# One table fewer, two bias products fewer, and the last weighted sum on another engine in a graph RK4 kernel

**Profile.** One profiled execution on the slowest core, in us unless ns is written; L12 is line 12 of the kernel. 1 busy time (PEld: TensorE's weight loads), 2 busy tenths in 40 slices (PEclk: granted clock), 3 DMA queues, 4 the chain that ended last, 5 costly groups with the idle time before them and its releaser, 6 DMA issues. The chain is left out here.

```text
span 5913.4 us, 115712 instructions
## 1 busy us (share of the span) xinstructions
PE 4323.6 (73%) x26353; PEld 3727.2 (63%) x26353; DVE 3605.3 (61%) x10823; ACT 2917.6 (49%) x10502; POOL 3976.2 (67%) x4436
## 2 busy tenths in 40 slices
PE   5777777888888888888875656567666766655676
PEld 5777766777778887787874555345435544544465
DVE  5455544666666666666655555349738945995355
ACT  3444544556666666666645533355554544333422
POOL 4787887777776666666655555567657756775566
PEclk8888888999999999999988766799999988888977
DMA  2333333333333333333325222344455544554422
GB/s 77 110 104 110 106 111 107 111 112 108 113 112 111 112 116 114 116 118 116 115 87 127 68 76 77 108 142 130 123 157 154 165 142 147 153 157 137 129 74 67
DMA packets 577661, 683.14 MB, mean 116 GB/s; under 512 B 66856, under 2 KB 439867, under 8 KB 577430
## 3 DMA queue, kind: packets, MB, share of 16 engines
q1 hardware_dynamic: 516438, 537.87, 26.8%
q0 software_dynamic: 61120, 144.14, 10.4%
HBM read 254.30 MB, written 428.31 MB: 115 GB/s over the span
## 5 line engine op out<-in xcount | busy, mean ns | idle before, releaser
L1245 PE MATMUL AB<-GA,SM 128*128 128x256 f32 (+1 forms) x2000 | 672.5, 423 | 446.6 <-DMA GA<-table_w,idx 185.3
L1250 PE MATMUL AB<-CR,M 128*128 128x256 f32 (+1 forms) x2000 | 687.4, 429 | 391.0 <-ACT CR L1328 383.5
L721 DVE TENSOR_TENSOR LO<-TB,HI 128x512 fp32r<-128x512 f32 x800 | 552.0, 690 | 677.8 <-ACT HI L657 675.4
L657 ACT CAST HI<-TB 128x512 fp32r<-128x512 f32 x800 | 468.1, 585 | 967.2 <-PE TB L136 965.6
L1172 POOL DMA_INDIRECT GA<-table_w,idx x600 | 606.4, 1011 | 346.0 <-POOL idx L1169 243.6
L672 ACT ACTIVATE square<-U 128x256 f32<-128x256 f32 x1600 | 652.8, 411 | 315.6 <-DVE U L738 303.3
L1245 PEld LDWEIGHTS AB<-GA,SM 128*128 128x128 f32 x2000 | 388.8, 221 | 588.9 <-ACT CR L1328 195.5
L1250 PEld LDWEIGHTS AB<-CR,M 128*128 128x128 f32 x2000 | 368.0, 214 | 596.0 <-ACT CR L1328 568.0
L129 PE MATMUL MB<-nw_hi,LO 128*128 128x256 f32 x2400 | 687.9, 287 | 0.0
L129 PE MATMUL MB<-nw_lo,HI 128*128 128x256 f32 x2400 | 687.2, 286 | 0.0
L129 PE MATMUL MB<-nw_hi,HI 128*128 128x256 f32 x2400 | 683.7, 285 | 0.0
(11 more groups left out here) (296 smaller groups left out, 13842.8 us busy)
## 6 DMA issues: line engine op xcount, KB each, us to landing
table_w<-WO SPq DMA_DIRECT2D x400, 256.0 KB, 2.0
table_w<-ZT SPq DMA_DIRECT2D x300, 256.0 KB
B<-table_w SPq DMA_DIRECT2D x300, 256.0 KB, 4.4
table_w<-WE SPq DMA_DIRECT2D x200, 256.0 KB, 2.0
table_ws<-WS SPq DMA_DIRECT2D x200, 256.0 KB, 2.0
table_x<-xt SPq DMA_DIRECT2D x200, 132.0 KB, 1.8
table_sx<-XS SPq DMA_DIRECT2D x200, 132.0 KB, 1.7
xt<-in_x_dram SPq DMA_DIRECT2D x200, 128.0 KB, 2.2
```

What stands on the lines that cost most here:

```text
L657: nc.scalar.copy(HI[l][:, :, :, :], turn(k)[:, :].rearrange("p (b g r) -> p b g r", b=KB, g=G)).then_inc(high[l], 1)
L721: nc.vector.tensor_tensor(LO[l][:, :, :, :], turn(k)[:, :].rearrange("p (b g r) -> p b g r", b=KB, g=G), HI[l][:, :, :, :].bitcast(fp32), ...
L1245: nc.tensor.matmul(AB[v % 2][:, g, 0:w], SM[v % 2][:, g, :], GA[v][:, g, 0:w], start=True, stop=False)
L1250: nc.tensor.matmul(AB[p][:, g, 0:w], M0[p][:, g, :], CR[1 - g][:, 0:w], start=False, stop=True).then_inc(summed, 1)
```

**Old kernel.**

| quantity | value |
|---|---|
| time, median of three runs | 5919.45 us (5910.58 to 5928.4) |
| profiled execution, own time | 5915.01 us |
| its span in the trace | 5913.4 us |
| busy share PE / DVE / ACT / POOL | 73% / 61% / 49% / 67% |
| granted TensorE clock, mean | 0.888 of full speed |
| POOL L833, one scaled vector, 128x512 | 1044 ns, 400 times `WE` and 400 times `WO` |
| DVE L738, one `U`, 128x512 | 683 ns |
| SP, store of `XS` into the second x table | 200 issues of 132 KB |
| SP, load of `xt` | 200 issues, 2.2 us to landing |
| POOL L1172, one gather from the first x table | 100 times, from 3134.0 to 3299.3 us |
| POOL L1172, one gather from the second x table | 100 times, from 3325.1 to 3719.5 us |

**Computes.**

```python
def gcn(x, W, b):                 # deg counts incoming edges plus one
    h = x @ W
    agg = segment_sum(h[src] * (dinv[src] * dinv[dst])[:, None], dst, N)
    return agg + (dinv * dinv)[:, None] * h + b
def f(z):
    return gcn(l2norm(gcn(z, Wf1, bf1)), Wf2, bf2) + z
y  = l2norm(gcn(x, W1, b1))       # 128 -> 256 features
k1 = f(y); k2 = f(y + 0.5 * k1); k3 = f(y + 0.5 * k2); k4 = f(y + k3)
y  = y + (k1 + 2 * k2 + 2 * k3 + k4) / 6
out = layernorm(x + gcn(y, W2, b2))
```

**Change tried.** The second x table goes: the inverse norm `S0` is written into a spare column of `xt` and stored with x, and in round 1 of the edge part the matrix of equal destinations `SM` is multiplied by that gathered column. `xt` is kept until step 5 and takes the place of `XK`; the constant `kb_bc` enters through the bias product of step 5. Of the three products with `bias_d` one stays; POOL adds the other two to `U1` as vectors. The last scaled vector and its sum into `WS` become one DVE operation for each half, after the reciprocal.

```diff
-                    if s == 0:
-                        wait_apart(sp, x_in[l], count(n, 16, 16))
-                        store(tables["x"], n, l, xt[:, l], t0_out, 2, 0)
...
+                        wait_apart(sp, s_done[l], count(n, 10, 2))
+                        store(tables["x"], n, l, xt[:, l], t0_out, 1, 0)
...
+                def following(i, k):
+                    s, l, n = slot(i, k)
+                    if s == 5:
...
+                            wait_apart(sp, res_done[l], count(n, 2, 1))
+                            sp.dma_start(xt[:, l, :, 0:D], by_row(x, after, l)).then_inc(x_in[l], 16)
...
                 def position(i, k):
-                    inputs(i, k)
+                    following(i, k - 2)
                     results(i, k - 3)
...
-                        nc.tensor.matmul(MB[l][:, :], ones_of[s - 2][:, :], bias_d[:, :, :].rearrange(flat), start=s == 2, stop=False,
-                                         skip_group_check=s > 2)
+                        if s == 2:
+                            nc.tensor.matmul(MB[l][:, :], ones_r[:, :], bias_d[:, :, :].rearrange(flat), start=True, stop=False)
...
+                        if s > 2:
+                            dve.wait_ge(moved[l], count(n, 2, s - 2))
...
-                    nc.vector.reciprocal((S if s else S0)[l][:, :], clamped[l][:, :]).then_inc(s_done[l], 1)
+                    nc.vector.reciprocal(S[l][:, :] if s else S0[l], clamped[l][:, :]).then_inc(s_done[l], 1)
+                    if s == 4:
...
+                        for g in range(G):
+                            ins = nc.vector.scalar_tensor_tensor(out=WS[l][:, g, :], in0=U[l][:, g, :], scalar=S[l][:, g:g + 1],
+                                                                 in1=WS[l][:, g, :], op0=ALU.mult, op1=ALU.add)
...
-                        nc.gpsimd.tensor_tensor(XS[l][:, :, :], xt[:, l], S0[l][:, :].unsqueeze(2).to_broadcast([P, G, XW]),
-                                                ALU.mult).then_inc(xs_done[l], 1)
-                    elif s < 5:
+                    if 1 <= s < 4:
...
-                        nc.gpsimd.tensor_tensor(XK[l][:, :, :], xt[:, l, :, 0:D], kb_bc[:, :, :].to_broadcast([P, G, D]),
-                                                ALU.add).then_inc(xs_done[l], 1)
...
+                    if 2 <= s < 4:
+                        nc.gpsimd.tensor_tensor(U1[l][:, :, :], U1[l][:, :, :], move_bc[s - 2][:, :, :].to_broadcast([P, G, H]),
+                                                ALU.add).then_inc(moved[l], 1)
...
-                    elif s == 4:
-                        pool.wait_ge(w_done[l], count(n, 4, 4))
-                        pool.wait_ge(ws_done[l], count(n, 3, 2))
-                        nc.gpsimd.tensor_tensor(WS[l][:, :, :], WS[l][:, :, :], WE[l][:, :, :], ALU.add).then_inc(ws_done[l], 1)
...
-                dve.sem_inc(prepared, 1)
+                dve.wait_ge(zt_in[0], 16)
+                dve.wait_ge(zt_in[1], 16)
+                nc.vector.memset(ZT[:, :, D + 1:D + 2], 1.0).then_inc(prepared, 1)
+                dve.wait_ge(prepared, 5)
...
+                        if s == 1:
+                            rounds = s * len(range(r, UNITS, RING))
+                            dve.wait_ge(src_in[r], (u - r) * (32 // RING) + (rounds + 1) * 32)
...
+                                ins = nc.vector.tensor_scalar(SM[p][:, g, :], seg_row, seg_of, GA[r][:, g, D + 1:D + 2],
+                                                              ALU.is_equal, ALU.mult)
```

More of the change, by code:

```diff
@@ L71, in bass_gnn_rk4_resnorm @@
     C_BF2 = 10.25 / 6.0
-    W_OF = {"x": XW, "sx": XW, "w1": H, "w2": H, "w3": H, "ws": H}
-    tables = {name: nc.dram_tensor(f"table_{name}", (T_ROWS - (E_PAD if w < H else 0), w), fp32).ap() for name, w in W_OF.items()}
+    W_OF = {"x": XW, "w1": H, "w2": H, "w3": H, "ws": H}
+    tables = {name: nc.dram_tensor(f"table_{name}", (T_ROWS, w), fp32).ap() for name, w in W_OF.items()}
     node_row = nc.dram_tensor("node_row", (N_PAD, 1), i32).ap()
@@ L153, in bass_gnn_rk4_resnorm @@
         bias_d = sb("bias_d", [P, G, H], fp32r, dense)
-        bias_p = sb("bias_p", [P, G, 2, D], fp32r, dense)
-        ones_of = [sb(f"ones_of{n}", [P, P], fp32r, dense) for n in range(3)]
+        bias_p = sb("bias_p", [P, 2, G, D], fp32r, dense)
+        ones_r = sb("ones_r", [P, P], fp32r, dense)
+        move_bc = [sb(f"move_bc{n}", [P, 1, H], fp32, dense) for n in range(2)]
         nw1 = [sb(f"nw1_{p}", [P, KB, H], fp32r, dense) for p in ("hi", "lo")]
@@ L176, in bass_gnn_rk4_resnorm @@
             mask = sb("mask", [P, 1], fp32, c)
-            masked = sb("masked", [P, 4, G, H], fp32, c)
+            masked = sb("masked", [P, 5, G, H], fp32, c)
             dsti = sb("dsti", [ET, 3, P], i32, c)
@@ L317, in _ @@
                 step(nc.vector.tensor_tensor(mask[:, :], ident[:, 0:1], ident[:, 32:33], ALU.add))
-                for n in range(3):
-                    step(nc.vector.tensor_scalar(ones_of[n][:, :], mask[:, :].to_broadcast([P, P]), float(1 << n), None,
-                                                 ALU.mult))
+                step(nc.vector.tensor_copy(ones_r[:, :], mask[:, :].to_broadcast([P, P])))
                 dve.wait_ge(w_flipped, 1)
@@ L341, in _ @@
                 step(nc.vector.tensor_tensor(prod[:, 2, :], e_bc[:, :], bf1_bc[:, :], ALU.subtract))
+                step(nc.vector.tensor_scalar(move_bc[0][:, 0, :], prod[:, 2, :], 2.0 / 7.0, None, ALU.mult))
+                step(nc.vector.tensor_scalar(move_bc[1][:, 0, :], prod[:, 2, :], 6.0 / 11.0 - 2.0 / 7.0, None, ALU.mult))
                 for of, (hi, lo) in ((raw_w1[:, :], w1), (prod[:, 0, :], a1w), (prod[:, 1, 0:D], gw),
@@ L348, in _ @@
                     step(nc.vector.tensor_tensor(lo, of, hi.bitcast(fp32), ALU.subtract))
-                for n, (of, to) in enumerate(((b1_bc, bias_y), (g1_bc, bias_r), (prod[:, 2, :], bias_d), (h_bc, bias_p))):
-                    w = D if n == 3 else H
+                for n, (of, to) in enumerate(((b1_bc, bias_y), (g1_bc, bias_r), (prod[:, 2, :], bias_d), (kb_bc[:, 0, :], bias_p),
+                                               (h_bc, bias_p))):
+                    w = D if n >= 3 else H
                     for g in range(G):
-                        to_g = to[:, 1, g, :] if n == 3 else to[:, g, :]
+                        to_g = to[:, n - 3, g, :] if n >= 3 else to[:, g, :]
                         m_g = masked[:, n, g, 0:w]
@@ L402, in bass_gnn_rk4_resnorm @@
             xt = sb("xt", [P, LANES, G, XW], fp32, c)
-            XS = [sb(f"XS{l}", [P, G, XW], fp32, c) for l in range(LANES)]
-            XK = [sb(f"XK{l}", [P, G, D], fp32, c) for l in range(LANES)]
             XH = [sb(f"XH{l}", [P, G, P], fp32r, c) for l in range(LANES)]
@@ L419, in bass_gnn_rk4_resnorm @@
             clamped = [sb(f"clamped{l}", [P, G], fp32, c) for l in range(LANES)]
-            S0 = [sb(f"S0_{l}", [P, G], fp32, c) for l in range(LANES)]
+            S0 = [xt[:, l, :, D + 1] for l in range(LANES)]
             S = [sb(f"S{l}", [P, G], fp32, c) for l in range(LANES)]
@@ L457, in bass_gnn_rk4_resnorm @@
             y_done = lane_sems("y_done")
-            xs_done = lane_sems("xs_done")
+            moved = lane_sems("moved")
             w_done = lane_sems("w_done")
@@ L535, in results @@
                     if s == 0:
[L536 to L543, removed]
+                        wait_apart(sp, s_done[l], count(n, 10, 2))
+                        store(tables["x"], n, l, xt[:, l], t0_out, 1, 0)
                     elif s in (1, 3):
-                        wait_apart(sp, w_done[l], count(n, 4, s))
+                        wait_apart(sp, w_done[l], count(n, 3, s))
                         store(tables["w1" if s == 1 else "w3"], n, l, WO[l][:, :, :], wo_out, 2, s // 2)
                     elif s == 2:
-                        wait_apart(sp, w_done[l], count(n, 4, s))
+                        wait_apart(sp, w_done[l], count(n, 3, s))
                         store(tables["w2"], n, l, WE[l][:, :, :], we_out, 2, 0)
@@ L552, in results @@
                         store(tables["ws"], n, l, WS[l][:, :, :], we_out, 2, 1)
+                def following(i, k):
+                    if slot(i, k) is None:
+                        return
+                    s, l, n = slot(i, k)
+                    if s == 5:
+                        after = (n[0], n[1] + 1) if not isinstance(n[0], int) else (n[0] + 1, 0)
+                        if not isinstance(n[0], int) or after[0] < ITERS:
+                            wait_apart(sp, t0_out[l], count(n, 16, 16))
+                            wait_apart(sp, res_done[l], count(n, 2, 1))
+                            sp.dma_start(xt[:, l, :, 0:D], by_row(x, after, l)).then_inc(x_in[l], 16)
                 def outputs(i, k):
@@ L571, in _ @@
                 for l in range(LANES):
-                    sp.wait_ge(t0_out[l], 32 * ITERS)
+                    sp.wait_ge(t0_out[l], 16 * ITERS)
```

(91 more changed lines are left out.)

**After the run.** The kernel now needs 4.6% more time.

The changed kernel takes 6193.09 us (median of four runs, 6189.02 to 6199.75); the kernel before took 5923.08 us beside it. The ratio is 1.046, 95% interval 1.044 to 1.048: 270 us slower, where 164 us faster was forecast. The profiled execution spans 6186.7 us.

The account below looks back on a forecast made before the run. It took POOL (81% busy) to set the early dense passes and PE (87%) the last; 5919 less 200 us (60 + 50 + 90) plus 20 given back made about 5740, cautiously 5755 us, range 5620 to 5890.

Parts of the forecast that it names:

- POOL's work: Dense part: POOL's removed operations minus two new adds over U1 give 1.1 to 1.6 us less a lane, 5.5 to 8 a pass.
- its gain in the first ten passes: Dense part, first ten passes, where POOL sets the pace: 6 us a pass less, 60 us in all.
- the 90 us expected from the last twenty passes: Dense part, last twenty passes, where PE sets the pace and waits for WS: 4 to 5 us a pass less.
- PE's two products: Dense part: PE loses two products of 512 columns per lane, some 0.25 us each, 2.4 us a pass.
- The rival named, a late reload of `xt`: Reload after step 5's residual: late SP or DVE stalls 200 lane tiles 2 to 3 us, about 6100 us; slower 0.12.
- the sum of 5740 us: Whole kernel: 5919 less 200 us from the dense part plus 20 given back, about 5740 us.
- The edge part: Round 0 starts only when all of ZT has landed, perhaps 15 us given back; round 1's earlier gather wait costs nothing.

**Why the prediction was wrong.**

The main cause of the measured outcome, 270 us slower, is the pair of adds that replaced two bias products: two operations of POOL for each lane, 1278 ns each and 511 us in all, in the slots of steps 2 and 3. The kernels with parts of the change show it; a pass is given for the first stretch (180 to 800 us, POOL also sets up rows) and the last (2100 to 2800 us):

| kernel | time, us | pass, first stretch | pass, last stretch |
|---|---|---|---|
| before | 5923 | 92.6 us | 68.2 us |
| second table gone, `xt` kept longer | 5922 | 88.5 us | 68.8 us |
| the same, last sum on DVE | 5826 | 82.0 us | 68.1 us |
| changed: the same, adds on POOL | 6193 | 89.4 us | 78.5 us |
| before, with the adds alone | 6216 | 98.4 us | 75.1 us |
| changed, last sum back on POOL | 6210 | 96.2 us | 75.0 us |

The adds cost 367 us with the last sum on DVE and 290 us in the kernel before.

- **POOL's work was netted over a pass.** The prediction added up what POOL loses (0.63, 0.74, 1.04 and 1.27 us a lane) and gains (two adds of 1.05 to 1.28), found 1.1 to 1.6 us less a lane, and booked that as a gain. The sizes were right: POOL is busy 252 us less. The step that failed is that a microsecond of POOL was taken to be worth the same in every step. What was removed lies in steps 0 and 4, what was added in steps 2 and 3, where POOL already had a scaled vector and a sum. Such a slot now takes POOL 3.5 us against 2.3 us that a slot has, up to three of them in a row, and the next scaled vector, on which PE's transposes wait, queues behind. PE's waits for those vectors went from 9 to 94 us in 800 us. With one POOL sum of step 2 left out and the adds kept the kernel took 5962 us, 231 us less for 252 us of POOL.
- **What was removed paid early and was lost again.** The prediction counted the relief of POOL by `XS` and `XK`, 1.37 us a lane, as part of its gain in the first ten passes. With only the second table gone a pass there is 4.1 us shorter, but none is gained in the last stretch, and the first gather waits 23 us longer (see the edge part, below): 5922 us in all, no difference.
- **The sum on DVE gained, but not where it was forecast.** It is worth 96 us with the products in place (5922 against 5826 us). PE's wait for `WS` did fall from 79 to 9 us in 800 us. But the 90 us expected from the last twenty passes did not come: a pass of the last stretch took 68.1 us with this sum on DVE, 68.8 without. PE's wait for `XL` rose from 13 to 50 us in its place. The traces show why, as a reading: DVE does the new sum ahead of `shift`, ACT's output `Y` waits for that (36 us, before 3), and ACT splits the next x only after `Y`; with the sum back on POOL both waits are short again (3 and 11 us). The gain came in the early passes, 82.0 us each instead of 88.5. With the adds in place the sum on DVE is worth only 16 us: 7 us a pass gained in the first stretch, 3.5 lost in the last.
- **PE's two products.** 2.4 us a pass was booked as a gain, at 0.25 us each. In the kernel before such a product holds up PE's next instruction by 0.24 to 0.34 us, mostly 0.32 (2500 to 2600 us), so the size was about right. With the adds alone in the kernel before PE has these products less too and the time still rises by 290 us; what they save by themselves was not measured.
- **The rival named, a late reload of `xt`, was wrong as well.** It put 2 to 3 us of stall on each of 200 lane tiles, which on the sum of 5740 us gives 6140 to 6340, not the 6100 named. Between 2000 and 2800 us the changed kernel shows no wait of PE for that load, and between 200 and 900 us 5.8 us. The outcome it described, slower, came by another way.
- **The edge part** was forecast to give back 15 us because its round 0 waits for all of `ZT`. That term was right in kind and too small: from ACT's last output of the dense part to the first gather it is 47 us instead of 23, with a wait of 31.7 us for the load of `ZT`. From the gather to the end it is 2776 us, before 2779.

What stays open: how much of the loss is TensorE's clock, which was not varied on its own. With the adds alone in the kernel before it was granted 0.98 in the last stretch, where before it was 0.99, and a pass is 6.9 us longer all the same; in the changed kernel, at 0.96, it is 10.3 us longer. Nor was the wait for `XL` removed by itself.

**What to carry to other kernels.**

When lanes are interleaved at different steps, an engine's work is counted by slot, not by pass: add up each engine's operations in each step, look where slots of the same step come in a row, and compare with the time of a slot. An engine at 50% busy can still set the pace in such a run and be idle between runs. Here 511 us of new POOL work in steps 2 and 3 cost 290 to 367 us, while some 460 us of POOL work taken out of step 4 and put on DVE were worth 96 us without those adds and 16 us with them. Before moving work to an engine with spare time, look at which of its gaps the work can really use: these adds had to be done between two steps of one lane, and issuing them and the sums two slots later brought back only 53 us. And read a small difference by stretch: twice here it was a gain and a loss that cancelled.

**What the hardware showed.**

A small VectorE operation can be held for as long as a GpSimd operation lasts. The `tensor_scalar` on a 128x2 tile took 0.17 us as a rule, and 1.25 us when it started while POOL was in an add. DVE's timeline of the changed kernel, then POOL's:

```profile
2508.22 1.25 DVE L793 TENSOR_SCALAR var<-mv 128x2 f32<-128x2 f32 x1
...
2512.23 0.17 DVE L793 TENSOR_SCALAR var<-mv 128x2 f32<-128x2 f32 x1
```

```profile
2508.17 1.28 POOL L843 TENSOR_TENSOR U<-U,move_bc 128x512 f32<-128x512 f32 x1
```

It ends at 2509.47, the add at 2509.45. From 1865 to 3290 us the trace has this 38 times: 19 times the operation starts 0.04 to 0.07 us into an add and takes 1.24 to 1.27 us, 19 times it starts 0.44 to 0.47 us into a scaled vector of 1.04 us and takes 0.61 to 0.63 us. The Trainium skill, "SBUF — State Buffer", summary rules, says that when VectorE is in a mode that uses two ports, or has two inputs in SBUF while GpSimd reads SBUF, the second to issue blocks until the first ends; these rows agree in that VectorE's operation ends with GpSimd's. In which mode it ran no row shows, and what it costs the kernel was not measured.

An add of two 128x512 tiles took POOL 1.28 us; VectorE's fused multiply and add of the same shape, with one input in PSUM, took 0.685 us, a ratio of 1.87. The Trainium skill, "GPSIMD Engine Reference", section 3.1, gives 1.96 for an add of 2048 elements on both engines (4497 against 2293 ns); the rows here, with 512 elements and another operation on VectorE, come near it.

After a run of gaps PE ran at the lower clock. In the changed kernel PE waited 0.69, 1.32 and 0.45 us between 2530.3 and 2534.7 us, as its timeline shows, and from 2535 us on its products took longer:

```profile
2531.04 0.66 PE L137 MATMUL TB<-ident,WS 128*128 128x128 f32 x4 [0.69 <-DVE WS L773]
2533.02 0.50 PE L606 MATMUL MB<-bias_y,ones_r 128*128 128x512 f32 x1 [1.32 <-DVE XL L716]
...
2534.68 0.72 PE L137 MATMUL TB<-ident,WE 128*128 128x128 f32 x4 [0.45 <-POOL WE L835]
...
2535.74 0.42 PE L130 MATMUL MB<-gw_lo,XH 128*128 128x128 f32 x1
```

The product with `gw_lo` took 0.28 us at 2503.52 us and 0.42 us here. The granted clock by stretches (start and end, length, busy us of the engines, clock, DMA share, GB/s):

```profile
2532.00:2535.00 3.00, 1.53 (x10) 1.28 (x11) 2.35 (x9) 2.75 (x12) 1.41 (x2) 1.00 0.34 128
2535.00:2541.00 6.00, 6.00 (x31) 5.91 (x29) 2.03 (x7) 2.40 (x10) 4.08 (x4) 0.51 0.34 131
2541.00:2546.00 5.00, 5.00 (x38) 4.91 (x38) 4.16 (x15) 2.38 (x11) 0.00 (x0) 0.90 0.17 53
```

It was granted 0.51 of 2.4 GHz, the level of 1.2 GHz, for six microseconds in which PE was busy without a gap; within the next stretch it rose to the full clock again, at about 2542 us. Over 2100 to 2800 us the mean fell from 0.99 to 0.96. That the gaps were the cause is not shown: in the kernel before PE waited up to 2.4 us at a time for `WS`, 79 us in 800, at a mean of 0.98.
